# Cosine and last layer's loops rearranged in a four-layer graph kernel, with the identity added to the adjacency on GpSimd

### Which function is being tuned?

```python
def _L1_gnn_ref(x, adj, beta):
    norm2 = jnp.linalg.norm(x, axis=1, keepdims=True)
    cos = beta[0] * (x @ x.T) / (norm2 @ norm2.T + 1e-07)
    masked = cos + (1.0 - adj) * -1000000000.0
    P = jax.nn.softmax(masked, axis=1)
    return P @ x

def _L2_gnn_ref(X, A, W, b):
    A_tilde = A + jnp.eye(n, dtype=A.dtype)
    deg = jnp.clip(A_tilde.sum(axis=1), 1e-12, None)
    d_inv_sqrt = deg ** (-0.5)
    A_norm = d_inv_sqrt[:, None] * A_tilde * d_inv_sqrt[None, :]
    out = (A_norm @ X) @ W.T + b
    return jax.nn.relu(out)

def _L3_gnn_ref(x, adj, kernels, att_kernels):
    conv = jnp.einsum('nd,hdf->hnf', x, kernels)
    a_self = jnp.einsum('hnf,hf->hn', conv, att_kernels[:, :F])
    a_neigh = jnp.einsum('hnf,hf->hn', conv, att_kernels[:, F:])
    scores = jax.nn.elu(a_self[:, :, None] + a_neigh[:, None, :], alpha=1.0)
    mask = jnp.exp(adj * NEG_BIG) * NEG_BIG
    p = jax.nn.softmax(scores + mask[None, :, :], axis=-1)
    out = jnp.einsum('hnm,hmf->hnf', p, conv)
    return out.transpose(1, 0, 2).reshape(N, H * F)

for layer in (L0, L1, L2, L3):
    h = jnp.maximum(_layernorm(x, axis=-1), 0.0)
    x = x + layer(h)
```

### What was edited?

Five things change.

- The cosine layer's turns start at step 22 and end by step 84, where it was 12 and 72. ScalarE does the dense exponential before the dot sums of a turn, one exponential replaces two, and its factor is multiplied in on VectorE (gauge1). The gains of a turn come one step later, and where a step has two turns the second has its dots a little later than the first.
- The cosine layer's rows of far nodes are no longer fetched, added and stored one at a time in the steps: the sums are scaled in four operations and scattered from where they lie. The layer's input rows come in one load, x1_far, and are added after the loop.
- The identity is added to the 32 diagonal tiles on GpSimd, and TensorE waits for it ahead of the aggregation.
- TURNS of the last layer goes from 80 to 72.
- The last layer's value_load of a turn's tile number is done a step ahead.

```diff
--- before.py
+++ after.py
@@ -25,12 +25,14 @@
 BETWEEN = 6
 FAR = T - HEAD
 BLOCKS = HEAD * P // NB
-TURNS = 80
+TURNS = 72
 FIRST_STEP = 12
 TURN_STEPS = 72
 LAND = 8
 TAIL = 4
 TURNS1 = 72
+FIRST1 = 22
+LAST1 = 84
 ROW1 = F + 3
 ROW3 = F + 4
 NO_NODE = -1e30
@@ -199,10 +201,11 @@
         sum1 = view(0, (FAR + 1) * (F + 1) * 4, F32).rearrange("p (i c) -> p i c", c=F + 1)
         landed1 = view(10836, LAND * ROW1 * 4, F32).rearrange("p (s c) -> p s c", c=ROW1)
         product = view(15028, 2 * (F + 1) * 4, F32).rearrange("p (k c) -> p k c", c=F + 1)
-        dot2 = view(16064, 16, F32).rearrange("p (r k) -> p r k", k=2)
-        scale2 = view(16080, 16, F32).rearrange("p (r k) -> p r k", k=2)
-        weight2 = view(16096, 16, F32).rearrange("p (r k) -> p r k", k=2)
-        per_row1 = view(16112, FAR * 4, F32)
+        dot2 = view(16064, 32, F32).rearrange("p (r k) -> p r k", k=2)
+        scale2 = view(16096, 32, F32).rearrange("p (r k) -> p r k", k=2)
+        weight2 = view(16128, 32, F32).rearrange("p (r k) -> p r k", k=2)
+        per_row1 = view(16160, FAR * 4, F32)
+        x1_far = view(53632, FAR * 512, F32).rearrange("p (i f) -> p i f", f=F)
         work = view(65792, 8192, F32).rearrange("p (b c) -> p b c", c=NB)
         w0s = view(66432, 512, F32)
         b0s = view(66944, 512, F32)
@@ -313,7 +316,7 @@
 
         def beside1(g):
 
-            return [s for s in range(TURNS1) if FIRST_STEP + s * (TURN_STEPS - FIRST_STEP) // TURNS1 == g]
+            return [s for s in range(TURNS1) if FIRST1 + s * (LAST1 - FIRST1) // TURNS1 == g]
 
         QB = N // NQ
         QT = T // TQ
@@ -407,8 +410,9 @@
                 sp.wait_ge(sem("x1b"), j + 3)
                 sp.dma_start(rows_of(attended, j), x_part).then_inc(sem("x1_stored"), 16)
                 sp.wait_ge(sem("x1_stored"), j * 16 + 16)
-            for u in range(TAIL):
-                sp.wait_ge(sem(f"row_out{u}"), 16 * len(range(u, FAR, TAIL)))
+            sp.wait_ge(sem("per_row1"), FAR // 5)
+            sp.dma_start(x1_far, x1_dram.rearrange("(i q) f -> q i f", q=P)[:, HEAD:T, :]).then_inc(sem("xr_in"), 16)
+            sp.wait_ge(sem("far_put"), 16 * FAR)
 
             blocks = sp.value_load(control[0:1, 1, 5:6], min_val=BLOCKS, max_val=J)
             with sp.If(blocks > BLOCKS):
@@ -451,7 +455,7 @@
             blocks = sp.value_load(control[0:1, 1, 5:6], min_val=BLOCKS, max_val=J)
             with sp.If(blocks > BLOCKS):
                 for u in range(TAIL):
-                    sp.wait_ge(sem(f"row_out{u}"), 32 * len(range(u, FAR, TAIL)))
+                    sp.wait_ge(sem(f"row_out{u}"), 16 * len(range(u, FAR, TAIL)))
                 with sp.Fori(BLOCKS, blocks) as j:
                     for h in range(HEADS):
                         sp.dma_start(moving[32 * h:32 * h + 3, 0:NB], rows_dram[:, 0, h, bass.ds(j * NB, NB)]
@@ -670,18 +674,15 @@
                     wait_reg(pool, sem("far_index"), s * 16 - (TURNS1 - 1) * 16)
                     for k in range(2):
                         fetch(landed1[:, k, :], table1, index_now[:, k:k + 1], "late1")
-            pool.wait_ge(sem("per_row1"), 1)
-            for i in range(FAR + 2):
-                if i < FAR:
-                    if i >= TAIL:
-                        pool.wait_ge(sem(f"row_out{i % TAIL}"), 16 * (i // TAIL))
-                    fetch(landed1[:, i % TAIL, 0:F], x1_dram, row_ids[:, i:i + 1], f"x_row{i % TAIL}")
-                if i >= 2:
-                    pool.wait_ge(sem("x_row_done"), i - 1)
-                    pool.indirect_dma_start(attended, bass.IndirectOffsetOnAxis(row_ids[:, i - 2:i - 1].bitcast(U32), 0),
-                                            landed1[:, (i - 2) % TAIL, 0:F], None
-                                            ).then_inc(sem(f"row_out{(i - 2) % TAIL}"), 16)
-
+            for i in range(FAR):
+                pool.wait_ge(sem("per_row1"), i // 5 + 1)
+                pool.indirect_dma_start(attended, bass.IndirectOffsetOnAxis(row_ids[:, i:i + 1].bitcast(U32), 0),
+                                        sum1[:, i, 1:F + 1], None).then_inc(sem("far_put"), 16)
+
+            pool.wait_ge(sem("xr_in"), 64)
+            for t in range(T):
+                d = spread(adj8[:, t, :], t)
+                nc.gpsimd.tensor_tensor(d, d, ident[:], ALU.add, saturate=False).then_inc(sem("looped2"), 1)
             pool.wait_ge(sem("y"), 4 * J)
             pool.wait_ge(sem("agg2"), T)
             for h in range(HEADS):
@@ -732,17 +733,17 @@
             for i in range(FAR + 2):
                 if i < FAR:
                     if i >= TAIL:
-                        pool.wait_ge(sem(f"row_out{i % TAIL}"), 16 * (i // TAIL) + 16 * len(range(i % TAIL, FAR, TAIL)))
+                        pool.wait_ge(sem(f"row_out{i % TAIL}"), 16 * (i // TAIL))
                     pool.indirect_dma_start(landed[:, i % TAIL, 0:F], None, x2_dram,
                                             bass.IndirectOffsetOnAxis(row_ids[:, i:i + 1].bitcast(U32), 0)
                                             ).then_inc(sem(f"x_row{i % TAIL}"), 16)
                 if i >= 2:
-                    pool.wait_ge(sem("x_row_done"), FAR + i - 1)
+                    pool.wait_ge(sem("x_row_done"), i - 1)
                     pool.indirect_dma_start(out, bass.IndirectOffsetOnAxis(row_ids[:, i - 2:i - 1].bitcast(U32), 0),
                                             landed[:, (i - 2) % TAIL, 0:F], None
                                             ).then_inc(sem(f"row_out{(i - 2) % TAIL}"), 16)
             for u in range(TAIL):
-                pool.wait_ge(sem(f"row_out{u}"), 32 * len(range(u, FAR, TAIL)))
+                pool.wait_ge(sem(f"row_out{u}"), 16 * len(range(u, FAR, TAIL)))
 
 
         @block.scalar
@@ -836,11 +837,8 @@
                                          ).then_inc(sem("dot2"), 1)
 
             def weights2(s, r):
-                act.wait_ge(sem("lift1"), s * 2 + 2)
-                act.wait_ge(sem("dot2"), s * 2 + 2)
-                for k in range(2):
-                    nc.scalar.activation(weight2[:, r, k:k + 1], dot2[:, r, k:k + 1], ACT.Exp, bias=nbeta,
-                                         scale=scale2[:, r, k:k + 1]).then_inc(sem("weight2"), 1)
+                act.wait_ge(sem("gauge1"), s + 1)
+                nc.scalar.activation(weight2[:, r, :], scale2[:, r, :], ACT.Exp, bias=nbeta).then_inc(sem("weight2"), 1)
 
             def norms_of(g):
                 if g % T == 0:
@@ -850,14 +848,18 @@
             norms_of(0)
             norms_of(1)
             for g in range(STEPS):
+                exponents(g, g % 4)
+                for s in beside1(g)[:1]:
+                    dots2(s, s % 4)
+                for s in beside1(g - 1)[1:]:
+                    weights2(s, s % 4)
                 if g + 2 < STEPS:
                     norms_of(g + 2)
-                for s in beside1(g):
-                    dots2(s, s % 2)
-                exponents(g, g % 4)
-                for s in beside1(g):
-                    weights2(s, s % 2)
-                if g == TURN_STEPS:
+                for s in beside1(g)[1:]:
+                    dots2(s, s % 4)
+                for s in beside1(g)[:1]:
+                    weights2(s, s % 4)
+                if g == LAST1:
                     turns = act.value_load(control[0:1, 1, 4:5], min_val=1, max_val=FAR * KEEP // 2)
                     with act.If(turns > TURNS1):
                         with act.Fori(TURNS1, turns) as s:
@@ -1094,6 +1096,7 @@
             pe.wait_ge(sem("w_in"), 16 * 6)
             pe_features(pe, 2, ht, w2s)
             pe.wait_ge(sem("split"), 2)
+            pe.wait_ge(sem("looped2"), T)
             for b in range(T // 2):
                 for u in range(2):
                     pe_aggregate(pe, b * 2 + u, u, "2", gs2, 3 * F, b * 2 + u + 1)
@@ -1518,7 +1521,7 @@
                 dve.wait_ge(sem("exp1"), g + 1)
                 nc.vector.tensor_tensor(w, w, adj.rearrange("p o n -> p (o n)"), ALU.mult).then_inc(sem("prob1"), 1)
 
-            def finish1(j, b):
+            def finish1(j, b, far=False):
 
                 dve.wait_ge(sem("pv1"), j * T + T + 4)
                 for s in range(4):
@@ -1527,6 +1530,10 @@
                 dve.wait_ge(sem("rinv1"), j + 1)
                 dve.wait_ge(sem("x_part"), j * 16 + 16)
                 for s in range(4):
+                    if far:
+                        ins = nc.vector.tensor_scalar(x_part[:, s, :], sums1(b, s)[:, 1:F + 1], rinv[:, s:s + 1], None,
+                                                      ALU.mult)
+                        continue
                     ins = nc.vector.scalar_tensor_tensor(x_part[:, s, :], sums1(b, s)[:, 1:F + 1], rinv[:, s:s + 1],
                                                          x_part[:, s, :], ALU.mult, ALU.add)
                 ins.then_inc(sem("x1b"), 1)
@@ -1548,8 +1555,14 @@
```

(81 more changed lines are left out.)

### What did one profiled run look like?

One profiled execution on the slowest core, in us unless ns is written; L12 is line 12 of the kernel. 1 busy time (PEld: TensorE's weight loads), 2 busy tenths in 40 slices (PEclk: granted clock), 3 DMA queues, 4 the chain that ended last, 5 costly groups with the idle time before them and its releaser, 6 DMA issues.

```text
span 2135.4 us, 32333 instructions
## 1 busy us (share of the span) xinstructions
PE 1348.2 (63%) x8485; PEld 868.0 (41%) x8485; DVE 1476.5 (69%) x3616; ACT 710.2 (33%) x1423; POOL 841.0 (39%) x945
## 2 busy tenths in 40 slices
PE   4899950166666664013656657548998757666777
PEld 3566630155555554013434435335556741111111
DVE  5899981499998998226576667483227337888898
ACT  4666500000000000002466776330002016666666
POOL 0000005266657666730555555400001026555545
PEclk9899975555555555555888898859998778888799
DMA  3999720221111111241322212300000231112211
GB/s 120 313 323 323 259 45 11 58 43 43 43 36 49 42 43 43 51 67 40 87 35 59 42 40 46 84 0 1 1 1 17 71 20 14 41 41 50 41 42 43
DMA packets 127899, 145.65 MB, mean 68 GB/s; under 512 B 25666, under 2 KB 110947, under 8 KB 127401
## 3 DMA queue, kind: packets, MB, share of 16 engines
q1 hardware_dynamic: 100816, 91.77, 14.3%
q0 software_dynamic: 26976, 52.58, 11.7%
HBM read 126.60 MB, written 17.66 MB: 68 GB/s over the span
## 4 chain that ended last, share of the span: by engine, by line
PE 25%; DVE 24%; issue 23%; DVEq 9%; POOL 7%; ACT 5%; DMA 5%; SPq 0%; POOLq 0%; ACTq 0%
PE ps L973 8%; PE ps L562 8%; DVE arena L1793 3%; DVEq L1423 3%; PE ps L1124 3%; PE ps L988 3%; DVE arena L1751 2%; DVE arena L1745 2%; ACT arena L835 2%; POOL arena L643 2%; ACT arena L829 2%; DVE arena L1557 2%; DVE ps L1415 2%; DVE arena L1544 1%; POOL sorted_lists L600 1%
## 5 line engine op out<-in xcount | busy, mean ns | idle before, releaser
L1028 PE MATMUL ps<-ident_bf,arena 128*128 128x128 bf16 x2272 | 268.0, 312 | 201.9 <-DVE small L1415 167.9
L622 POOL DMA_INDIRECT arena<-v_table,index_now x320 | 304.3, 951 | 157.8 <-DVE arena L1426 90.2
L1028 PEld LDWEIGHTS ps<-ident_bf,arena 128*128 128x128 bf16 x2272 | 230.8, 146 | 239.3 <-DVE small L1415 204.8
L1149 PE MATMUL ps<-arena 128*65 128x512 f32 x384 | 224.1, 714 | 48.8 <-DVE arena L1751 48.8
L705 POOL DMA_INDIRECT arena<-head_rows,arena x160 | 154.0, 963 | 195.1 <-DVE arena L1793 83.1
L973 PE MATMUL ps<-arena,adj 128*128 128x385 bf16 x1024 | 212.4, 331 | 9.8 <-DVEq L1206 9.8
L1070 PE MATMUL ps<-arena 128*128 128x129 f32 x768 | 125.2, 313 | 120.2 <-DVE arena L1519 120.2
L643 POOL DMA_INDIRECT arena<-unit_rows,arena x144 | 139.2, 967 | 149.3 <-DVE arena L1557 77.5
L1070 PEld LDWEIGHTS ps<-arena 128*128 128x128 f32 x768 | 109.0, 217 | 195.4 <-DVE arena L1519 177.3
L1247 DVE MAX8 arena<-ps 128x8 f32<-128x512 f32 x256 | 176.5, 690 | 10.3 <-PE ps L988 7.2
L1415 DVE CUSTOM_DVE_ANT_0 ps<-arena,ps,small 128x2048 f32<-128x2048 f32 x71 | 167.2, 2355 | 16.4 <-issue 14.2
(11 more groups left out here) (267 smaller groups left out, 2260.7 us busy)
## 6 DMA issues: line engine op xcount, KB each, us to landing
arena<-adj_t SPq DMA_DIRECT2D x128, 512.0 KB, 5.3
arena<-v_table,index_now POOLq DMA_INDIRECT x320, 2.5
x_rows<-arena SPq DMA_DIRECT2D x2, 2048.0 KB, 11.4
arena<-head_rows,arena POOLq DMA_INDIRECT x160, 2.6
arena<-unit_rows,arena POOLq DMA_INDIRECT x144, 2.6
head_rows<-arena SPq DMA_DIRECT2D x1, 2112.0 KB, 6.7
unit_rows<-arena SPq DMA_DIRECT2D x1, 2096.0 KB, 7.2
v_table<-arena POOLq DMA_DIRECT2D x32, 64.0 KB, 4.7
```

The lines of the kernel that those rows point to most:

```text
L622: pool.indirect_dma_start(gathered[:, s % SLOTS, :], None, table, bass.IndirectOffsetOnAxis(index_now[:, s:s + 1].bitcast(U32), 0)).then_i ...
L1028: ins = nc.tensor.matmul(ps[:, 4 * half + t // 4, (t % 4) * P:(t % 4 + 1) * P], column[:, tt:tt + 1].to_broadcast([P, P]), ident_bf[:], st ...
L1149: ins = nc.tensor.matmul(ps[0:FH + 1, 4 + b * 2 + h, :], cp[:, t, h, :], work3[w][:, h, :], start=(t == 0), stop=(t == T - 1))
```

### How fast was the old version?

| | us |
|---|---|
| median of 3 runs | 2131.01 |
| lowest and highest | 2130.83, 2136.07 |
| the profiled execution's own time | 2137.09 |
| span of the profiled execution | 2135.4 |
| VectorE busy | 1476.5 (69%) |
| TensorE busy | 1348.2 (63%) |
| GpSimd busy | 841.0 (39%) |
| ScalarE busy | 710.2 (33%) |

### What was expected?

The prediction took an engine ring to bound the cosine layer's turn steps and VectorE the last layer. Terms of -42, -14, -11 and -20 us sum to -87, or 2044; it forecast 2048 us, range 2018 to 2085.

### What happened to the run time?

The edit saved 4.5% of the run time.

| | before | after |
|---|---|---|
| median | 2132.8 us (4 runs) | 2038.1 us (4 runs) |
| span of the profiled execution | 2135.4 | 2037.0 |
| ratio to before | | 0.9554, 95% interval 0.9538 to 0.9571 |

The kernel is 94.7 us faster. The two traces put the difference of the spans, 98.4 us, here. A stretch runs from the start of one instruction to the start of the next one named.

A forecast was written before the change was run, and what follows sets the result against it.

The forecast's parts named there:

- The ring: Cosine layer's steps with turns: a VectorE-ScalarE ring sets the pace; cutting it takes 242 us to about 205.
- The window: Cosine layer: starting turns at step 22 spares 11.2 us of waiting for own rows; whole layer put at -42 us.
- The identity: Between the layers: 32 diagonal additions (17.7 us) leave the path for GpSimd, a new addition costs 3.4; net -14 us.
- The last layer: Last layer, paced by VectorE: eight padding turns fewer give -11 us, loading the tile number ahead gives -20 us.
- The total: Whole kernel: terms sum to -87 us, or 2044; a little less taken, forecast 2048 us, faster with chance 0.94.

### Why was the prediction right in its total and wrong in three terms?

The main cause of the 94.7 us is the cosine layer, and in it the ring between VectorE and ScalarE that was cut. The layer's dense steps and turns went from 336.4 to 274.8 us. With the old order of a turn put back (dots ahead of the dense exponential, two small exponentials in place of one, gains in the same step) the kernel was 34.8 us slower, and with the old window put back (turns in steps 12 to 71, not 22 to 83) it was 20.3 us slower. The second cause is the last layer, 367.2 to 324.0 us: 24.3 us for loading the tile number a step ahead and 16.4 us for eight turns fewer.

**The ring.** The prediction said that a ring set the pace of a step with a turn: VectorE's lift (the product of fetched rows with the tile's own), ScalarE's dots (their sums), ScalarE's dense exponential, VectorE's mask, and VectorE's gains (the weighted rows added to the sums). It said that cutting the ring would bring 242 us down to about 205. The cut was right: 241.6 went to 207.9 us, and with the old order in 62 steps it was 242.0. VectorE's wait for the dense exponential fell from 49.1 to 0.5 us. The state behind it was only half right. The prediction took each engine's own work, 2.9 us for a step with one turn and 4.4 for one with two, as the new limit, but for 52 and 10 such steps that is 195 us and not 205. The measured stretch is 13 us longer than these prices, and the chain of the changed kernel names the fetches: 27.5% their landing, 22.9% GpSimd's issue of them, and VectorE's lift stands 24.5 us for rows. So 205 was near by luck: the price of a step left the fetches out, and the sum was 10 us too high.

**The window.** The prediction put the whole cosine layer at -42 us, and it was -61.6 us, less 3.9 us given back behind the loop: -57.7. This is the term that was mis-sized, and by its own parts too: 37 us of the ring and the 11.2 us of waiting for the far nodes' own rows, which are fetched once ahead of the first turn, are 48 already, without any of the 19.9 us of waits for fetched rows at the layer's end. With the old window alone the kernel was 20.3 us slower: the own rows were waited for again with 13.1 us, and with 60 steps for 72 turns the stretch was 8.1 us longer, not shorter, than with 62. The way of the far nodes' results out of the sums is the rest. The last 24 steps, without turns, took 54.3 us before, with a fetch, an addition and a store for each of the 20 tiles in them, and 42.3 us in the run with the old window, where the sums are scaled and scattered together. That is 12.0 us, of which 2.3 us behind the loop (21.3 us to the landing, 19.0 before) and the 2.8 us addition of the layer's input were given back, so 6.9 us stay. This last part was read from traces and not tried alone. The three parts, 34.8, 20.3 and 6.9 us, add up to 62 us where 54.9 us were gained with that addition counted in, so they overlap.

**The identity.** The prediction took 17.7 us off the chain and put 3.4 us on it, net -14 us. Measured: from the landing of the rows to the first aggregation matmul 61.0 us before, 61.9 after; with the additions back on VectorE the kernel took the same time (ratios 0.9551 and 0.9554). That GpSimd has the time was right: it was done at 1349.0 us, 41.7 us ahead of that matmul. The step from there, "so they leave the path", brought nothing, for two reasons. First, two small tensor_scalars of VectorE on the nodes' degrees, 0.2 us alone, stood 11.2 us beside the additions. With them done ahead of the additions the kernel was 9.2 us faster than the changed one. Second, VectorE's additions had been hiding TensorE's and ScalarE's first feature products. From VectorE's inverse degrees to its first feature operation there were 17.6 us before, and 4.7 us stayed with the additions gone, in which VectorE waited for ScalarE. So 12.9 us went there. Ahead of it 11.0 us came at the degrees and 2.8 us for the added 128x2560, near the estimate. With 18.6 us in place of 18.8 for the feature operations up to the first aggregation this makes the +0.9, to within 0.2 us.

**The last layer.** The prediction had -31 us: 11 for the padding turns at 1.4 us each, and 20 for the tile number. The mechanism was right and both sizes were low. Eight turns put back cost 16.4 us, 2.05 us each. The 1.4 us is near VectorE's own work on a turn: four gains of 0.28 us and two small operations of 0.16 make 11.5 us for eight. But eight turns more also mean 20 double steps in place of 12, and VectorE waited 14.2 us for fetched rows in place of 7.7. The two together, 18.0 us, are close to the 18.4 us by which the steps with turns grew. The tile number loaded late cost 24.3 us, and VectorE's waits for issue came back as 23.8 us.

**The total.** It was forecast at 2048 us and measured at 2038.1. The forecast of the gain was 15.7 us too small in the cosine layer, 12.2 too small in the last layer and 14.9 too large for the identity. These errors cancel in part, so that the total came nearer than its terms is luck.

**The shared port.** The Trainium skill, "SBUF — State Buffer", section "Who interferes with whom", says that VectorE and GpSimd share a pair of ports, that a VectorE instruction in a two-port mode or with two SBUF inputs contends with a GpSimd instruction that reads SBUF, and that the one that comes second stands until the first is done. The changed trace agrees in part. The addition of 128x2560, with two SBUF inputs, ran its 2.8 us, and GpSimd's first addition, begun 0.06 us behind it, took 3.36 us where the median is 0.93. The 32 bn_stats, with one input, took 6.3 us both before and beside the additions. The degrees' tensor_scalar stood longer than one instruction of GpSimd, however: it did not get in between 32 additions that followed each other, and ended with the last of them. The layer norm's tensor_scalars, in the run with the degrees moved ahead, did get in, delayed by 4.1 us in 16. The two differ in size (128x32 and 128x128) and in their scalars (constants in the one, values read from SBUF in the other). What makes this difference was not tried and stays open.

### What carries over to other kernels?

Work taken off an engine is worth only what the next instruction of that engine doesn't wait for: look at what the other engines finished under its cover and add that up before taking the whole duration as gain. Before work goes to GpSimd, list VectorE's small instructions that run beside it, and do those that depend on nothing else ahead. When a ring between engines is cut, ask which loop comes next, here fetch, gain and fetch again: where VectorE waits for fetches, padding turns cost more than VectorE's own work on them.

### What did the runs show of the hardware that was not expected?

A tensor_scalar of 128x32 floats took 11.2 us beside 32 additions of GpSimd, in the changed kernel and in the four experiments that left both in place (11.2 us in each), against 0.2 to 0.3 us without them.

In the last layer GpSimd's issue of a fetch became longer: a mean of 1.24 us in the changed kernel against 0.95 us with the tile number loaded late. The traces show beside what. Of the 144 issues of the changed kernel 51 took from 1.55 to 1.92 us. Each of them began while VectorE ran the mask's scalar_tensor_tensor of 128x1024 (L1764), whose two inputs lie in SBUF, and ended 0.81 or 0.82 us after it. The 57 that began beside L1758, of the same size but with one input in PSUM, took 0.95 us at most. Lines of the changed kernel's timeline (start, us, engine and instruction):

```profile
1763.59 1.21 DVE L1758 SCALAR_TENSOR_TENSOR arena<-arena,ps 128x1024 f32<-128x1024 f32 x1
...
1763.81 0.94 POOL L706 DMA_INDIRECT arena<-head_rows,arena  x1 [0.30 <-issue]
...
1764.80 1.22 DVE L1764 SCALAR_TENSOR_TENSOR arena<-arena,adj 128x1024 f32<-128x1024 f32 x1
...
1765.06 1.77 POOL L706 DMA_INDIRECT arena<-head_rows,arena  x1 [0.30 <-issue]
```

The cosine layer has the same at smaller size: of the 21 issues that began under its mask's tensor_tensor (L1522, 0.68 us, both inputs in SBUF) and at least 0.16 us ahead of its end, 20 ended 0.81 or 0.82 us after it, and took up to 1.43 us. With the tile number loaded late one issue of the last layer took more than 1.3 us. Whether the longer issues cost time there was not tried.
